# A six-layer local attention kernel: values projected once per token, and gathered per chunk through DRAM

**Profile.** How to read it: one execution, slowest core, us unless ns; L and a number is a source line. 1 busy time by engine, 2 the same in 40 slices (tenths; PEclk the granted TensorE clock), 3 DMA queues, 4 the chain that set the end, 5 groups by cost and what they waited for, 6 DMA issues and landing times. The chain is left out here.

```text
span 977.4 us, 18332 instructions; the slowest of 8 cores (958.2 to 977.4 us)
## 1 busy us (share of the span) xinstructions
PE 790.5 (81%) x6391; PEld 436.0 (45%) x6391; DVE 630.8 (65%) x1630; ACT 533.8 (55%) x1514; POOL 207.3 (21%) x255
## 2 busy tenths in 40 slices
PE   2667787662999999996898889898888989889977
PEld 1356322320232333333455545554554665566566
DVE  4997799764777777713775566466747646745662
ACT  2311566400555555573785577566746756845772
POOL 0100100100120000000562055205504522620340
PEclk9778899665899999997999989999999899987895
DMA  4100050045100000000520152025206204301210
GB/s 116 35 1 1 10 155 0 16 64 62 23 1 1 2 2 1 2 1 16 169 63 21 61 137 49 11 72 121 51 2 166 66 2 128 79 15 26 50 27 6
DMA packets 31365, 44.63 MB, mean 46 GB/s; under 512 B 6995, under 2 KB 27062, under 8 KB 30374
## 3 DMA queue, kind: packets, MB, share of 16 engines
q1 hardware_dynamic: 29100, 42.72, 18.3%
q10 hardware_dynamic: 1470, 0.57, 0.3%
q0 software_dynamic: 704, 0.18, 0.1%
HBM read 20.48 MB, written 0.13 MB: 21 GB/s over the span
## 5 line engine op out<-in xcount | busy, mean ns | idle before, releaser
L927 DVE TENSOR_REDUCE part_max<-psum 128x1 f32<-128x512 f32 (+3 forms) x256 | 148.4, 633 | 58.2 <-PE psum L794 55.8
L915 ACT ACTIVATE weights<-psum 128x936 f32<-128x936 f32 (+3 forms) x128 | 109.4, 884 | 100.2 <-PE psum L823 76.7
L1298 ACT ACTIVATE probs<-psum,neg_max,q_scale 128x86 f32<-128x86 f32 (+5 forms) x320 | 130.1, 424 | 44.8 <-DVE neg_max L1380 44.8
L1351 DVE TENSOR_TENSOR products<-psum,tabs 128x464 f32<-128x464 f32 (+5 forms) x192 | 89.3, 525 | 47.8 <-ACT sq_k L1268 30.1
L1436 POOL TENSOR_TENSOR probs<-probs,inv_sums 128x344 f32<-128x344 f32 (+5 forms) x96 | 63.6, 663 | 106.6 <-DVE inv_sums L1389 64.8
L794 PE MATMUL psum<-k_all,q_all 49*128 49x512 bf16 (+3 forms) x256 | 62.3, 406 | 26.6 <-DVE part_max L927 20.5
L1139 PE MATMUL psum<-ys,w_qk 128*128 128x464 f32 (+5 forms) x192 | 76.3, 523 | 8.8 <-PEq L1467 6.5
L1216 PE MATMUL psum<-turned_sb,v_win 86*64 86x54 f32 (+5 forms) x1280 | 56.9, 232 | 29.8 <-DVE turned_sb L1397 29.5
L1151 PE MATMUL psum<-w_v,ys 128*86 128x512 f32 (+5 forms) x160 | 77.9, 611 | 0.0
L1397 DVE COPY turned_sb<-psum 86x512 f32<-86x512 f32 (+5 forms) x96 | 56.8, 592 | 30.2 <-PE psum L1201 30.0
L1201 PE MATMUL psum<-ident,probs 128*86 128x128 f32 (+5 forms) x320 | 57.1, 295 | 15.2 <-ACT v_win L1259 10.5
(11 more groups left out here) (240 smaller groups left out, 1512.1 us busy)
## 6 DMA issues: line engine op xcount, KB each, us to landing
w_qk<-in_w_qk SPq DMA_DIRECT2D x6, 1024.0 KB
swapped<-products SPq DMA_DIRECT2D x32, 116.0 KB, 2.3
swapped<-products SPq DMA_DIRECT2D x32, 108.0 KB, 2.3
swapped<-products SPq DMA_DIRECT2D x32, 98.0 KB, 2.2
w_v<-in_w_v SPq DMA_DIRECT2D x6, 512.0 KB
wo<-in_w_out SPq DMA_DIRECT2D x6, 512.0 KB
swapped<-products SPq DMA_DIRECT2D x32, 90.5 KB, 2.2
swapped<-products SPq DMA_DIRECT2D x32, 81.5 KB, 2.2
```

The source lines that it names most:

```text
L915: act.activation(r.weights[:, g % 4, :, q0:BT], r.pairs[g % 2][:, :, q0:BT], ACT.Exp).then_inc(sem.exp_done, 1)
L927: dve.tensor_reduce(r.part_max[:, half, qt, kb:kb + 1], slot_bank(slot)[:, 0:max_keys(qt, kb)], AX.X, ALU.max).then_inc(sem.slot_taken, 1)
L1298: e = act.activation(r.probs[:, n % 3, part, g * kc:(g + 1) * kc], s_ps[part][:, g * kc:(g + 1) * kc], ACT.Exp, bias=r.neg_max[:, n % 2, i ...
L1351: dve.tensor_tensor(r.products[:, n % 2, j, x0:WIN], bank[:, 0:WIN - x0], r.tabs[:, s, j, x0:WIN], ALU.mult).then_inc(sem.multiplied, 1)
```

**Starting point.**

- time, median of 3 runs: 975.03 us (974.35 to 977.66)
- the profiled execution: its own time, and the span of its slowest core: 980.28 us, 977.4 us
- spans of the 8 cores: 958.2 to 977.4 us
- TensorE busy: 790.5 us (81% of the span)
- VectorE busy: 630.8 us (65%)
- ScalarE busy: 533.8 us (55%)
- GpSimd busy: 207.3 us (21%)
- DMA, moved in all: 44.63 MB, 46 GB/s on the mean

**Computes.**

```python
q, k, v = jnp.split(x @ Wqkv, 3, -1)         # x: tokens x 128, 16 heads of 64
q = rotate(l2norm(q) * qs); k = rotate(l2norm(k) * ksc)
bk2, bv2 = (look(bk), look(bv))              # each block of 32 with the 32 keys before it
sim = jnp.einsum('bhwie,bhwje->bhwij', bq, bk2) * 8.0
sim = jnp.where(mask, -jnp.finfo(sim.dtype).max, sim)
out = jnp.einsum('bhwij,bhwje->bhwie', jax.nn.softmax(sim, -1), bv2)
x = x + out.reshape(b, n, 1024) @ Wo
x = x + ffn_layer(x, ...)
```

**Change tried.** The values are projected once for every 128 tokens (4, 4, 4, 3, 3, 3 tiles a half instead of 8, 8, 6, 6, 6, 6 chunks) into `v_tok`, in steps -4 and -3 for the first half of the heads and in steps -1 and 0 for the second. SyncE stores each half to DRAM (`v_rows`) after swap 1 or swap 4, and after swap 2 or swap 5 it waits for the store and reads the half back into `v_win` in four transfers: even and odd chunks, each in a part of 80 or 64 rows (the largest multiple of sixteen in kc) and the rest. The attention of units 0 to 3 waits for the first half, that of units 4 to 7 for the second. The next layer's weights now follow swaps 2 to 7 instead of swaps 0 to 5.

```diff
     k_banks, q_banks = (r.banks[0], r.banks[2]), (r.banks[1], r.banks[3])
     s_ps, t_ps, o_ps = r.banks[4:6], r.banks[6], r.banks[7]
-    VS = 2 * lay.chunks
-    v_done = sum(2 * LAYERS[i].chunks for i in range(l))
+    VT = -(-nk // P)
+    VALUES_IN = {-4: range(0, 2), -3: range(2, VT), -1: range(VT, VT + 2), 0: range(VT + 2, 2 * VT)}
+    v_done = sum(2 * -(-LAYERS[i].keys // P) for i in range(l))
     mask = slice(sum(LAYERS[i].cols for i in range(l)), sum(LAYERS[i].cols for i in range(l + 1)))
     STEPS = range(-4, UNITS + 1)
     def values_in(t):
-        return range(min(VS, 2 * (t + 4)), min(VS, 2 * (t + 4) + 2))
+        return VALUES_IN.get(t, ())
+
+    def copies_by(upto, e):
+
+        assert v_done % 2 == 0
+        return v_done // 2 + (upto + 1 - e) // 2
     def values_by(t):
-        return (v_done + min(VS, 2 * (t + 5))) // 2
+        return sum(len(values_in(i)) for i in range(-4, t + 1))
     def there(u):
         return 0 <= u < UNITS
...
     def v_bank(j):
         return (t_ps, o_ps)[j % 2]
+
+    def tile_tokens(i):
+        return min(P, nk - i * P)
     with nc.Block() as block:
...
                                  r.products[src * HALF:(src + 1) * HALF, n % 2, 2:4, k0:WIN]
                                  ).then_inc(sem.swapped[n % 2], 16)
+            def store_values(half):
+
+                for e in range(2):
+                    sp.wait_ge(sem.v_copied[e], copies_by((half + 1) * VT, e))
+                full = nk // P
+                sp.dma_start(r.v_rows[half, 0:full * P, :].rearrange("(i p) d -> p i d", p=P), r.v_tok[:, half, 0:full, :]).then_inc(sem.v_stored, 16)
+                if nk > full * P:
+                    sp.dma_start(r.v_rows[half, full * P:nk, :], r.v_tok[0:nk - full * P, half, full, :]).then_inc(sem.v_stored, 16)
+
+            def place_windows(half):
+
+                stores = sum(2 * (-(-LAYERS[i].keys // P) - LAYERS[i].keys // P + 1) for i in range(l))
+                sp.wait_ge(sem.v_stored, 16 * (stores + (half + 1) * (VT - nk // P + 1)))
+                for odd in range(2):
+                    windows = r.v_rows[half, odd * qc:odd * qc + lay.chunks * qc, :].rearrange("(j r) d -> r j d", r=2 * qc)
+                    for rows in (slice(0, kc // 16 * 16), slice(kc // 16 * 16, kc)):
+                        sp.dma_start(r.v_win[rows, odd:lay.chunks:2, half * BT:(half + 1) * BT], windows[rows, :, :]).then_inc(sem.v_placed[half], 16)
+
             sp.wait_ge(sem.products_cleared, l + 1)
             for u in range(UNITS):
                 swap_halves(u)
-                if l + 1 < DEPTH and u < W_DMAS:
-                    load_weights(sp, r, sem, l + 1, u)
+                if u in (1, 4):
+                    store_values(u // 4)
+                if u in (2, 5):
+                    place_windows(u // 5)
+                if l + 1 < DEPTH and u >= UNITS - W_DMAS:
+                    load_weights(sp, r, sem, l + 1, u - (UNITS - W_DMAS))
         @block.tensor
         def _(pe):
...
                               ).then_inc(sem.projected, 1)
             def project_values(j):
-                half, c = j // lay.chunks, j % lay.chunks
+                half, i = j // VT, j % VT
                 if j >= 2:
-                    pe.wait_ge(sem.v_copied[j % 2], (v_done + j) // 2)
-                u = j // 2 - 4
-                if u > 0:
-                    pe.wait_ge(*((sem.turned_copied, 2 * unit(u)), (sem.out_copied, slot(u)))[j % 2])
-                first = k0 + c * qc
-                pe.matmul(v_bank(j)[0:kc, :], r.ys[:, first:first + kc], r.w_v[s][:, half * BT:(half + 1) * BT], start=True, stop=True
+                    pe.wait_ge(sem.v_copied[j % 2], copies_by(j, j % 2))
+                first, size = k0 + i * P, tile_tokens(i)
+                pe.matmul(v_bank(j)[0:size, :], r.ys[:, first:first + size], r.w_v[s][:, half * BT:(half + 1) * BT], start=True, stop=True
                           ).then_inc(sem.v_made, 1)
             def norms_k(u):
...
                 pe.wait_ge(sem.normalised, 2 * n + part + 1)
                 wait(pe, sem.turned_copied, 2 * n + part)
-                pe.wait_ge(sem.v_copied[0], values_by(u))
+                pe.wait_ge(sem.v_copied[0], copies_by(values_by(u), 0))
                 for g in range(lay.pairs):
                     mm = pe.transpose(t_ps[0:kc, g * P:(g + 1) * P], r.probs[:, n % 3, part, g * kc:(g + 1) * kc], r.ident[:, :])
                 mm.then_inc(sem.turned, 1)
...
                     pe.wait_ge(sem.turned_copied, 2 * unit(u) + part + 1)
                 wait(pe, sem.out_copied, slot(t))
                 if there(t):
-                    pe.wait_ge(sem.v_copied[1], values_by(t))
+                    pe.wait_ge(sem.v_copied[1], copies_by(values_by(t), 1))
+                    pe.wait_ge(sem.v_placed[t // 4], 64 * (l + 1))
                 for c in range(lay.chunks):
                     first = c // 2 * P + c % 2 * 64
                     for u, part in heads:
...
             def copy_values(js):
                 for j in js:
                     if j % 2 == 0:
-                        half, c = j // lay.chunks, j % lay.chunks
+                        rows = slice(0, tile_tokens(j % VT))
                         act.wait_ge(sem.v_made, v_done + j + 1)
-                        act.copy(r.v_win[0:kc, c, half * BT:(half + 1) * BT], v_bank(j)[0:kc, :]).then_inc(sem.v_copied[0], 1)
+                        act.copy(r.v_tok[rows, j // VT, j % VT, :], v_bank(j)[rows, :]).then_inc(sem.v_copied[0], 1)
             def square(u):
                 n = unit(u)
...
             def copy_values(js):
                 for j in js:
                     if j % 2 == 1:
-                        half, c = j // lay.chunks, j % lay.chunks
+                        rows = slice(0, tile_tokens(j % VT))
                         dve.wait_ge(sem.v_made, v_done + j + 1)
-                        dve.tensor_copy(r.v_win[0:kc, c, half * BT:(half + 1) * BT], v_bank(j)[0:kc, :]).then_inc(sem.v_copied[1], 1)
+                        dve.tensor_copy(r.v_tok[rows, j // VT, j % VT, :], v_bank(j)[rows, :]).then_inc(sem.v_copied[1], 1)
             def multiply(u, i):
...
     sem.queries_stacked = [ctx.enter_context(nc.semaphore(f"queries_stacked{m}")) for m in range(2)]
     sem.wD_loaded = [ctx.enter_context(nc.semaphore(f"wD_loaded{i}")) for i in range(2)]
     sem.v_copied = [ctx.enter_context(nc.semaphore(f"v_copied{e}")) for e in ("_act", "_dve")]
+    sem.v_stored = ctx.enter_context(nc.semaphore("v_stored"))
+    sem.v_placed = [ctx.enter_context(nc.semaphore(f"v_placed{half}")) for half in range(2)]
     return sem
...
                     dve.wait_ge(sem.pad_hidden, 2)
                     shift_tokens(dve, r, sem, slice(0, WIN))
+            r.v_rows = nc.dram_tensor("value_rows", (2, 5 * P, BT), fp32, kind="Internal").ap()
             for l in range(DEPTH):
                 with ExitStack() as a:
-                    r.v_win = sb(f"v_win{l}", [KC_MAX, 8, INNER], within=a)
+                    r.v_tok = sb(f"v_tok{l}", [P, 2, -(-LAYERS[l].keys // P), BT], within=a)
+                    r.v_win = sb(f"v_win{l}", [KC_MAX, LAYERS[l].chunks, INNER], within=a)
                     r.products = sb(f"products{l}", [P, 2, 4, WIN], within=a)
                     r.swapped = sb(f"swapped{l}", [P, 2, 2, WIN], within=a)
                     r.k_sum = sb(f"k_sum{l}", [P, WIN], within=a)
```

**Outcome.** Change in run time: +1.4%.

| | before | after |
|---|---|---|
| median of 4 runs | 976.35 us (974.35 to 977.68) | 991.88 us (990.91 to 995.44) |
| ratio to before, 95% interval | | 1.0136 (1.0102 to 1.0170) |
| profiled execution, span of its slowest core | 980.28, 977.4 us | 992.63, 990.8 us |
| median over the cores of the mean granted clock | 0.907 | 0.881 |
| median over the cores of layers 0 to 5, us each | 95.5, 93.7, 80.4, 80.6, 77.6, 80.3 | 100.3, 94.0, 85.2, 87.7, 79.8, 79.7 |

The kernel became 1.36% slower, 15.5 us by the medians. (A layer is timed from the small GpSimd memset that opens it to the next one.) Layers 0, 2, 3 and 4 are longer by 4.8, 4.8, 7.1 and 2.2 us, the others about as before.

A forecast was written before the change was run, and what follows sets the result against it. Inside a layer TensorE was taken to come nearest to the bound. From 975 us, 13 us for the saved products came off and 1 us of loss around the swaps was added: 963 us, range 944 to 984 us.

The forecast's parts named there:

- 38 products less are 37 us of TensorE: Value products in the layers: 38 of 80 go, worth 37 us of TensorE, 13 us of it gained in steps 1 to 3.
- the second swap comes sooner: First steps of a layer: with the weights moved back, layer 1's second sum, idle 5.76 us for its transfer, starts sooner.
- the earlier second swap and the later fourth one (swap 3) cancel: First steps of a layer: earlier and later swaps cancel within 3 us a layer, about 1 us lost in all.
- The strongest way to slower: Every layer: values end after attention could begin, swap 3 held; 24 us against 13 gained, 986 us; slower by over 0.3%: 0.20.
- the likeliest case: Whole kernel: 963 us predicted, with faster by over 0.3% given a chance of 0.70.

**Why the prediction was wrong.**

The main cause of the measured outcome: the trip through DRAM puts some 23 MB more on the core's DMA engines. A large part of it is issued in each layer just ahead of swap 3, the four small transfers that exchange the rotary halves of unit 3, and these halves, which the unit's rotated keys need, arrive late. In layer 3 they landed 8.2 to 9.3 us after issue instead of 2.2, and the sum that takes them started 33.6 us into the layer instead of 23.7. With store, reading back and the wait for them left out, and attention multiplying the projected tiles as they lie, the kernel took 966.99 us instead of 991.88. With all transfers kept but attention not waiting for the placed values it took 997.21 us. So about 24 us (by the ratios to before, 1.0136 against 0.9895) come from the transfers delaying other transfers and what follows from that, and none that can be measured from waiting for the values themselves.

- That 38 products less are 37 us of TensorE, of which some 13 us reach the end: the first half right, the second somewhat high. The records of the value products fell from 77.9 to 41.8 us. Without the trip the kernel was about 10 us faster than before (967 against 977 us), and 8 us faster (5 to 11 in the interval) with the weight loads in their old places too. A part of the 36 us was lost to slower products: inside the layers TensorE's busy time fell by 23 us without the trip, from 439.9 to 417.2, while its granted clock went from 0.95 to 0.935.
- That with the weights moved back the second swap comes sooner: right in the trace, 2.39 us of waiting in layer 1 instead of 5.76, and worth little: with the trip left out, putting the weights back in their old places changed the ratio from 0.9895 to 0.9917, inside both intervals.
- That the earlier second swap and the later fourth one (swap 3) cancel, within 3 us a layer and with 1 us left over: this is the step that failed. No row stood behind the 1 us: the change took 991.88 us, and the kernel with the 38 products less, but without the trip and with the weights in their old places, 970.37, so the term measured about 21 us (24 for the trip, less some 2 for the weights). The fourth swap's sum fell back by 8.7, 5.7, 6.9, 9.9, 4.4 and 2.2 us in layers 0 to 5. The early gain isn't there to set against it, since it is mostly gone before the steady steps. I had named the bytes in the queue and never put a time on them. The page before had a rate, 169 GB/s in its fullest slice: 1044 KB read back and 1024 KB of w_qk are some 12 us by it, where swap 3 landed 6 to 7 us later than before. And there was next to no slack: in layer 3 before, swap 3 was issued from 749.35 us on and its sum started at 753.57.
- The strongest way to slower, store and reading back ending after attention could begin and swap 3 held behind them, 4 us a layer, 986 us: the right mechanism in its second half (swap 3 is held in every layer), wrong in its first (attention waiting for its values; it did wait once on the slowest core, 3.41 us in layer 3, but taking that wait away gained nothing). That its price, 24 us, met the measured one is in part luck: against the kernel without the trip the layers grew by 1.8 to 8.8 us each. The gain set against it was 10 us, not 13, and the kernel before took 976.35 us beside it, so the time came out 6 us above that case. The fault was to give the likeliest case to the other side.
- Not in the sum at all: TensorE's clock. In layer 3, after TensorE had stood 3.41 us for its values, from 768.4 to 783 us, it was granted 0.50, the 1.2 GHz level, and the key and query products of a unit took 2.67 us instead of 1.43. Over the run the median granted clock of the cores was 0.881 after against 0.907 before. With the same TensorE records, the layers had TensorE busy 436.3 us with the transfers (none waiting for the values) and 417.2 us without, medians over the cores, at 0.895 and 0.935. So the transfers cost clock as well. That the stalls bring this about is argued, not shown: without the trip, too, the clock was 0.57 for 12 us of layer 3, with TensorE busy 10.45 of them.
- Of the trip's 24 us, the place of w_qk (the next layer's largest weights, 1 MB) ahead of swap 3 accounts for perhaps 5 (986.80 us with the weights in reverse order, within what the intervals leave open), and the wait for the store for nothing that was seen (989.65 and 997.42 us without it). The rest goes with the trip's own bytes. Issuing the trip from ScalarE made it 1005.17 us, with ScalarE itself held up; how much of the delay is order in one queue and how much the DMA engines' rate was not separated.

The Trainium skill, "DMA: Bandwidth & Descriptors", section "Issuing engines are not separate DMA queues", says that DMAs from any engine run on the same 16 DMA engines and interleave, and that issuing from several saves issue time only. The run with the trip on ScalarE agrees as far as it goes: the two swaps of layer 3 landed after 3.4 to 7.4 us, not after the 2.2 us that they took before, though w_qk had gone ahead of them in their own queue.

**What to carry to other kernels.**

A transfer that replaces arithmetic is paid by the small transfers that come after it: before moving work into a queue, list what small, urgent transfer is issued next, and divide the bytes ahead of it by the rate that the trace shows. Latency that one expects to hide must be compared with the slack of those neighbours, not with the slack of the data moved. The rate gives the size and not the number: here some 12 us by the sum, 6 to 7 us measured. And a saving on TensorE does not count in full where its clock moves: without the trip 36 us less of value products were 23 us less of busy time in the layers, and about 10 us less at the end.

**What the runs showed of the hardware.**

Two stores that look alike are not: layer 3's half is stored as 256 rows and 106 rows. While the second drained, the DMA share and rate of 40 slices from 757.9 to 761.3 us were

```profile
DMA  7265599955152211111111111111111111110101
GB/s 158 82 133 133 168 219 246 229 144 109 65 186 82 89 65 48 48 48 48 48 48 48 48 48 48 48 48 72 48 48 58 41 58 41 58 41 34 68 34 51
```

one tenth of the 16 DMA engines at about 48 GB/s for the last 2.2 us, and SyncE stood 3.9 us for the two stores. That it was the second store that drained there is inferred from the order of the queue, where only swap 2 stood behind it. The Trainium skill, "DMA: Bandwidth & Descriptors", section "Why a DMA increments its semaphore by 16 and not by 1", says that such a transfer is spread over the largest number of engines up to 16 that divides its outer size, which for 106 is 2; the trace agrees, with a DMA share of 0.13 from 759.1 to 761.3 us, about 2 of the 16. SyncE's wait for it cost nothing that could be measured, since the run without that wait was no faster. But that run still had the store in the queue, ahead of swap 2: the last transfer of this swap was issued at 756.9 us and landed 5.4 us later, and unit 2's sum stood 5.35 us, until 762.41. In layers 0, 1, 2 and 4, whose second store has another number of rows, swap 2 landed after at most 3.1, 2.3, 2.7 and 3.8 us. What the store costs in this way was not measured by a run.

The other thing not expected was how much the transfers cost in clock: for the same records TensorE was busy 19 us longer inside the layers with them, at 0.895 mean granted clock against 0.935 (medians over the cores).
